# A graph attention layer on one core: one small buffer declared after the transposed adjacency instead of before it

## The chip, the cores and the metric

The kernel runs on one core of a Trainium2 chip. The metric is the device time of one execution in microseconds (us); lower is better. The core has five engines with queues of their own: TensorE (PE; its weight loads are listed as PEld), VectorE (DVE), ScalarE (ACT), GpSimd (POOL) and SyncE (SP, which here issues all DMAs). SBUF is the memory on the core, 128 partitions wide; PSUM holds what TensorE sums.

## The reference

For 32 graphs of 512 nodes with 1024 features (float32), 16 heads of 64 features each:

```
Wh  = x @ W                                    # 512 x 1024 per graph
e   = leaky_relu(Wh . a_first + Wh . a_second) # one number per node and head
att = softmax(where(adj == 0, -9e15, e)) * adj # 512 x 512 per head
out = layernorm(x + elu(att @ Wh))             # over the 1024 features
```

The score e depends only on the row, not on the neighbour, so all kept entries of a row of the softmax have one value for a head. The product with att is therefore the plain product adj @ Wh, with each row scaled by one coefficient for each head.

## The kernel before

One pass of the program treats one graph, called a batch: 32 batches, written as the first two, a loop over pairs of them, and the last two. A batch has T = 4 row tiles (t) of 128 nodes and C = 2 column halves (c) of 512 features.

TensorE does two stages for a batch. The projection (`wh_unit`, L426, matmul on L445) runs 8 units, one for each tile and half; a unit sums 8 slices of features (k), each in three passes, since x and W are split into a high and a low part to keep float32's precision: xT_hi with w_hi, xT_hi with w_lo, xT_lo with w_hi. That is 24 matmuls a unit and 192 a batch, each 128x128 weights (a slice of xT_hi or xT_lo) and 512 moving columns (of w_hi or w_lo). The aggregation (`agg_unit`, L449, matmul on L469) runs 8 units too; a unit sums over 4 tiles of neighbours (j), in two passes with the same weights: `adjT[:, t, j, :]` with wh_hi and with wh_lo. That is 8 matmuls a unit and 64 a batch. All units take turns on four PSUM banks, so a unit waits until the one four before it has been read.

VectorE forms wh_lo (L688) and the product with a (L693), sums it to scores (L700), counts neighbours (L711), works out the coefficient of each row (`coefs`, L746; coef on L784), scales the aggregated rows into v_sb (`scale`, L787, L796), finishes elu (L805), and takes the row statistics (L815, L826). It joins the two 16-bit planes of the transposed x into x_joined (L680) and forms xT_lo (L665). ScalarE forms wh_hi (L575), xT_hi (L517), the planes of x (L527), the exponentials (L585, L588), the normalised rows (L593), and adjT (`keep_adj`, L560, L564) as float32r from the transposed adjacency adjT_b. POOL adds x (L345) and works out the factors of the layer norm (L352 to L361). SP issues the loads, the stores and the transposing DMAs: turning (the planes of x, L245) and adjT_b (the adjacency, L241).

The order is written out by hand with semaphores. For this change the waits around the aggregation count: a unit among the first four waits for VectorE's product of the projection's unit in that bank, the first tile's units wait for each wh_lo, and the last four wait for the scale of the unit four before (v_done). The first scale waits for coef.

Buffers lie in SBUF in the order of their declaration, each starting at the next multiple of 32 bytes. Ahead of the kernel's own lie 16384 bytes for descriptors and four constants of 32 bytes each, so w_hi starts 128 bytes past a multiple of 256. w_hi, w_lo, x_sb, xT_hi, xT_lo, wh_hi, wh_lo, adj_int, adj_b and adjT_b have sizes that are multiples of 256 bytes and so start 128 past a multiple of 256 as well. Then come five small ones of 32 bytes each:

```python
        size = sb("size", [P, T], F32)
        size_max = sb("size_max", [P, T], F32)
        size_top = sb("size_top", [P, 1], F32)
        size_all = sb("size_all", [P, 1], F32)
        wide_flag = sb("wide_flag", [P, 1], I32)
        adjT = sb("adjT", [P, T, T, P], F32R)
```

128 + 5 x 32 = 288, so adjT (L80) starts 32 bytes past a multiple of 256 (at byte 172320), and so do x_joined, turning, v_sb, p_sb, prod, a_sum, seen, squares and ident, which follow it. A slice `adjT[:, t, j, :]` is 512 bytes of each partition. wide_flag is written once, at the end (L380), and read once by each engine.

Of the kernel before, what the change touches and what calls it, by code (L numbers as in the profile page):

```python
# [23 lines left out]
I32 = mybir.dt.int32  # L24
# [6 lines left out]
P = 128  # L31
# [8 lines left out]
def gat_resnorm(nc: bass.Bass, x, adj, W, a, out):  # L40
# [13 lines left out]
    with ExitStack() as ctx:  # L54
        def sb(name, shape, dt):
            return ctx.enter_context(nc.sbuf_tensor(name, shape, dt))
# [19 lines left out]
        size_max = sb("size_max", [P, T], F32)  # L76
        size_top = sb("size_top", [P, 1], F32)
        size_all = sb("size_all", [P, 1], F32)
        wide_flag = sb("wide_flag", [P, 1], I32)
        adjT = sb("adjT", [P, T, T, P], F32R)  # L80
        x_joined = sb("x_joined", [P, K, P], F32)
        turning = sb("turning", [P, 2, D], F32)
# [4 lines left out]
        seen = sb("seen", [P, N], U8)  # L87
        squares = sb("squares", [P, N], BF16)
        ident = sb("ident", [P, P], F32)
        zero = sb("zero", [P, 1], F32)  # L90
        eps = sb("eps", [P, 1], F32)
        minus_half = sb("minus_half", [P, 1], F32)
# [855 lines left out]
```

## Time and profile before

| | us |
|---|---|
| three executions, median (lowest to highest) | 1976.11 (1975.05 to 1978.82) |
| the profiled execution, first to last instruction (its span) | 1972.2 |
| median less that span | 3.9 |
| TensorE busy with matmuls in it | 1895.2 |
| VectorE, ScalarE, POOL busy in it | 1616.3, 1173.0, 646.1 |

The span is that of one execution under the profiler; what lies around it (launch and end) isn't in it, and no time of that execution other than its span is given. Busy time counts an engine's instructions, and matmuls overlap in it. In the rows, L469 is line 469 of the kernel, `out<-in` names the tiles written and read.

### The profile page before, as it was taken

To read this page: it belongs to the slowest core of one execution; us is meant where nothing else is said; L and a number is where in the kernel's file an instruction comes from. 1 tells how busy PE (TensorE), PEld (TensorE's weight loads), DVE (VectorE), ACT (ScalarE), POOL (GpSimd) and SP (SyncE) were. 2 spreads that over 40 slices of the span, in tenths; PEclk is the share of its full clock that TensorE was granted. 3 is DMA by queue.
4 is the path that set the end of the run, shared out by engine and by line. 5 is a ranking of instruction groups with operands and counts; after the bars stand their busy time and mean duration, and the time that the engine had idled before them with its cause. 6 is when DMAs were issued, how large, how long until landed. Compare 5 with 4: busy or idle time off the path is not lost.

```text
span 1972.2 us, 27306 instructions
## 1 busy us (share of the span) xinstructions
PE 1895.2 (96%) x8208; PEld 1538.2 (78%) x8208; DVE 1616.3 (82%) x2799; ACT 1173.0 (59%) x1583; POOL 646.1 (33%) x650
## 2 busy tenths in 40 slices
PE   8999999999999999999999999999999999999993
PEld 7877787777877778877778877778777788777782
DVE  6878887888888888878888888888888888888875
ACT  6555665566655566655666655666655666555653
POOL 0232332333333233333334333333332343333343
PEclk9999999999999999999999999999999999999996
DMA  7454544445444545444454445454444554445531
GB/s 222 112 123 141 140 120 120 120 141 138 130 124 122 140 134 138 130 120 120 141 138 132 131 122 134 141 138 120 130 119 134 141 137 127 120 130 141 139 97 55
DMA packets 389488, 256.28 MB, mean 130 GB/s; under 512 B 338128, under 2 KB 338128, under 8 KB 389328
## 3 DMA queue, kind: packets, MB, share of 16 engines
q1 hardware_dynamic: 389456, 255.91, 47.0%
q8 instruction: 13, 0.21, 0.0%
q14 instruction: 19, 0.16, 0.0%
HBM read 105.91 MB, written 67.11 MB: 88 GB/s over the span
## 4 chain that ended last, share of the span: by engine, by line
PE 35%; DVE 21%; DMA 11%; issue 11%; POOL 10%; ACT 8%; SPq 3%; DVEq 1%; ACTq 0%; POOLq 0%
PE units L445 20%; PE units L469 15%; DMA turning<-turning 9%; ACT turning L527 5%; POOL rstd L355 4%; DVE xT_lo L665 4%; DVE wh_lo L688 3%; DVE prod L693 3%; POOL var_eps L352 3%; ACT wh_hi L575 2%; DMA x_sb<-in_x 2%; DVE seen L711 2%; SPq L245 2%; DVE stats L815 2%; POOL shift L361 1%
## 5 line engine op out<-in xcount | busy, mean ns | idle before, releaser
L445 PE MATMUL units<-w_hi,xT_hi 128*128 128x512 f32 x2048 | 798.3, 390 | 2.1 <-DVE w_lo L909 2.1
L445 PE MATMUL units<-w_hi,xT_lo 128*128 128x512 f32 x2048 | 798.2, 390 | 0.0
L445 PE MATMUL units<-w_lo,xT_hi 128*128 128x512 f32 x2048 | 798.2, 390 | 0.0
L445 PEld LDWEIGHTS units<-w_hi,xT_hi 128*128 128x128 f32 x2048 | 385.1, 188 | 82.8 <-DVE xT_lo L665 2.5
L445 PEld LDWEIGHTS units<-w_hi,xT_lo 128*128 128x128 f32 x2048 | 385.0, 188 | 80.7
L445 PEld LDWEIGHTS units<-w_lo,xT_hi 128*128 128x128 f32 x2048 | 385.1, 188 | 80.4
L469 PE MATMUL units<-wh_hi,adjT 128*128 128x512 f32 x1024 | 411.7, 402 | 36.7 <-DVE v_sb L796 20.9
L345 POOL TENSOR_TENSOR x_sb<-p_sb,x_sb 128x1024 f32<-128x1024 f32 x127 | 329.7, 2596 | 311.0 <-DVE p_sb L805 310.6
L469 PE MATMUL units<-wh_lo,adjT 128*128 128x512 f32 x1024 | 405.3, 396 | 0.0
L352 POOL TENSOR_TENSOR var_eps<-mean_var,eps 128x1 f32<-128x1 f32 x128 | 83.3, 650 | 962.8 <-DVE mean_var L826 962.8
L665 DVE TENSOR_TENSOR xT_lo<-x_joined,xT_hi 128x512 fp32r<-128x512 f32 x252 | 303.0, 1245 | 0.4
L688 DVE TENSOR_TENSOR wh_lo<-units,wh_hi 128x512 fp32r<-128x512 f32 x256 | 175.2, 684 | 152.9 <-ACT wh_hi L575 152.8
L517 ACT ACTIVATE xT_hi<-x_joined 128x512 fp32r<-128x512 f32 x252 | 155.2, 630 | 207.7 <-DVE x_joined L680 202.2
L469 PEld LDWEIGHTS units<-wh_hi,adjT 128*128 128x128 f32 x1024 | 192.7, 188 | 107.3 <-DVE v_sb L796 34.3
L575 ACT ACTIVATE wh_hi<-units 128x512 fp32r<-128x512 f32 x256 | 150.4, 587 | 201.8 <-PE units L445 201.1
L593 ACT ACTIVATE x_sb<-x_sb,shift,rstd 128x1024 f32<-128x1024 f32 x128 | 159.1, 1243 | 160.5 <-POOL shift L361 160.5
L527 ACT ACTIVATE turning<-x_sb 128x2048 uint16<-128x2048 uint16 x126 | 239.4, 1900 | 3.9 <-DMA x_sb<-in_x 3.9
L796 DVE TENSOR_TENSOR v_sb<-units,coef 128x512 f32<-128x512 f32 x256 | 169.2, 682 | 86.8 <-PE units L469 81.6
L469 PEld LDWEIGHTS units<-wh_lo,adjT 128*128 128x128 f32 x1024 | 192.9, 188 | 44.1
L680 DVE COPY x_joined<-turning 128x1024 uint16<-128x1024 uint16 x252 | 172.8, 741 | 44.4 <-DMA turning<-turning 44.4
L700 DVE TENSOR_REDUCE e_row<-prod 128x8 f32<-128x512 f32 x256 | 175.7, 686 | 17.8
L693 DVE TENSOR_TENSOR prod<-units,a_sum 128x512 f32<-128x512 f32 x256 | 174.1, 680 | 0.0
(55 smaller groups left out, 1366.4 us busy)
## 6 DMA issues: line engine op xcount, KB each, us to landing
x_sb<-in_x SPq DMA_DIRECT2D x128, 512.0 KB, 3.4
out<-x_sb SPq DMA_DIRECT2D x128, 512.0 KB, 2.6
adj_int<-in_adj SPq DMA_DIRECT2D x128, 256.0 KB, 2.8
v_sb<-in_W SPq DMA_DIRECT2D x8, 256.0 KB, 6.5
x_sb<-in_W SPq DMA_DIRECT2D x8, 256.0 KB, 7.1
adjT_b<-adj_b SPq DMA_TRANSPOSE x128, 2.5
turning<-turning SPq DMA_TRANSPOSE x126, 4.5
p_sb<-in_a SPq DMA_DIRECT2D x1, 1024.0 KB, 10.3
```

The source lines that it names most:

```text
L345: pool.tensor_tensor(x_sb[:, s, t, :], p_sb[:, t % 2, :], x_sb[:, s, t, :], ALU.add).then_inc(res_done, 1)
L445: mm = pe.matmul(bank, xs[:, t % 2, k, :], ws[:, k, cols(c)], start=(k == 0 and i == 0), stop=(k == K - 1 and i == 2))
L469: mm = pe.matmul(bank, *pair, start=(j == 0 and i == 0), stop=(j == T - 1 and i == 1))
L527: act.activation(x_planes.rearrange("p (h d) -> p h d", h=2), x_sb[:, s, t, :].bitcast(U16).rearrange("p (d h) -> p h d", h=2), ACT.Identi ...
L575: act.activation(wh_hi[:, t, cols(c)], units[:, u % R, :], ACT.Identity).then_inc(wh_hi_done, 1)
L593: act.activation(x_sb[:, s, t, :], x_sb[:, s, t, :], ACT.Identity, bias=shift[:, t:t + 1], scale=rstd[:, t:t + 1]).then_inc(normed, 1)
L665: dve.tensor_tensor(xT_lo[:, t % 2, KC * c:KC * (c + 1), :], source, xT_hi[:, t % 2, KC * c:KC * (c + 1), :].bitcast(F32), ALU.subtract).t ...
L680: dve.tensor_copy(words.rearrange("p (m h) -> p h m", h=2), planes[:, :, BANK * c:BANK * (c + 1)]).then_inc(joined, 1)
L688: dve.tensor_tensor(wh_lo[:, t, cols(c)], units[:, u % R, :], wh_hi[:, t, cols(c)].bitcast(F32), ALU.subtract).then_inc(wh_lo_done, 1)
L693: dve.tensor_tensor(prod[:, :].rearrange("p (h f) -> p h f", f=F), units[:, u % R, :].rearrange("p (h f) -> p h f", f=F), a_sum[:, HC * c: ...
L700: dve.tensor_reduce(e_row[:, t, HC * c:HC * (c + 1)], prod[:, :].rearrange("p (h f) -> p h f", f=F), AX.X, ALU.add).then_inc(e_done, 1)
L796: dve.tensor_tensor(v_sb[:, t, cols(c)].rearrange("p (h f) -> p h f", f=F), units[:, a_unit % R, :].rearrange("p (h f) -> p h f", f=F), co ...
```

## The change

wide_flag is declared after ident instead of ahead of adjT. adjT then starts at 128 + 4 x 32 = 256, a multiple of 256 bytes (byte 172288). The nine buffers behind it, x_joined to ident, move by the same 32 bytes, also to multiples of 256. Nothing else is changed: zero and all that follow it stay where they were.

```diff
         size_max = sb("size_max", [P, T], F32)
         size_top = sb("size_top", [P, 1], F32)
         size_all = sb("size_all", [P, 1], F32)
-        wide_flag = sb("wide_flag", [P, 1], I32)
         adjT = sb("adjT", [P, T, T, P], F32R)
         x_joined = sb("x_joined", [P, K, P], F32)
         turning = sb("turning", [P, 2, D], F32)
...
         seen = sb("seen", [P, N], U8)
         squares = sb("squares", [P, N], BF16)
         ident = sb("ident", [P, P], F32)
+        wide_flag = sb("wide_flag", [P, 1], I32)
         zero = sb("zero", [P, 1], F32)
```

## Rows read from the trace of the kernel before

**Rows 1.** The page's head, and TensorE's granted clock in 40 slices (9: full).

```profile
span 1972.2 us, 27306 instructions
...
PEclk9999999999999999999999999999999999999996
```

**Rows 2.** Groups by line: TensorE's matmuls and weight loads (busy us, mean ns | idle).

```profile
L445 PE MATMUL units<-w_hi,xT_hi 128*128 128x512 f32 x2048 | 798.3, 390 | 2.1 <-DVE w_lo L909 2.1
...
L469 PE MATMUL units<-wh_lo,adjT 128*128 128x512 f32 x1024 | 405.3, 396 | 0.0
...
L445 PEld LDWEIGHTS units<-w_hi,xT_lo 128*128 128x128 f32 x2048 | 385.0, 188 | 80.7
...
L469 PEld LDWEIGHTS units<-wh_lo,adjT 128*128 128x128 f32 x1024 | 192.9, 188 | 44.1
```

**Rows 3.** Timeline of TensorE (start us, us), projection: first and last of 71 matmuls.

```profile
1000.05 0.39 PE L445 MATMUL units<-w_hi,xT_hi 128*128 128x512 f32 x1
...
1015.91 0.39 PE L445 MATMUL units<-w_lo,xT_hi 128*128 128x512 f32 x1
```

**Rows 4.** Timeline of TensorE: aggregation, first and last of 28; tenth matmul after it.

```profile
1031.79 0.39 PE L469 MATMUL units<-wh_hi,adjT 128*128 128x512 f32 x1
...
1038.09 0.39 PE L469 MATMUL units<-wh_lo,adjT 128*128 128x512 f32 x1
...
1040.39 0.39 PE L445 MATMUL units<-w_hi,xT_hi 128*128 128x512 f32 x1
```

**Rows 5.** Waits: who waited for whom, us in total, times, longest us.

```profile
DVE x_joined L680 <- DMA turning<-turning: 44.4, 39, 3.2
...
PEld units L469 <- DVE v_sb L796: 34.3, 31, 1.2
...
PEld units L469 <- DVE wh_lo L688: 29.2, 32, 2.8
```

**Rows 6.** The chain that ended last (start us, us), around one aggregation.

```profile
1030.74 7.73 PE units L469 x32
1038.48 5.49 PE units L445 x24
```

**Rows 7.** Timeline of VectorE around the same aggregation, idle time in brackets.

```profile
1029.58 0.22 DVE L784 TENSOR_TENSOR coef<-powers,z_sum 128x64 f32<-128x64 f32 x1
...
1038.51 0.69 DVE L796 TENSOR_TENSOR v_sb<-units,coef 128x512 f32<-128x512 f32 x1 [1.17 <-PE units L469]
1039.12 1.38 DVE L680 COPY x_joined<-turning 128x1024 uint16<-128x1024 uint16 x2
```

**Rows 8.** Groups by line: work on buffers that start at 32 or 128 past.

```profile
L345 POOL TENSOR_TENSOR x_sb<-p_sb,x_sb 128x1024 f32<-128x1024 f32 x127 | 329.7, 2596 | 311.0 <-DVE p_sb L805 310.6
L665 DVE TENSOR_TENSOR xT_lo<-x_joined,xT_hi 128x512 fp32r<-128x512 f32 x252 | 303.0, 1245 | 0.4
...
L909 DVE TENSOR_TENSOR w_lo<-x_sb,w_hi 128x512 fp32r<-128x512 f32 x8 | 5.4, 691 | 0.0
...
L909 DVE TENSOR_TENSOR w_lo<-v_sb,w_hi 128x512 fp32r<-128x512 f32 x8 | 5.2, 689 | 1.9 <-ACT w_hi L641 1.9
L641 ACT ACTIVATE w_hi<-x_sb 128x512 fp32r<-128x512 f32 x8 | 5.1, 633 | 0.4
L641 ACT ACTIVATE w_hi<-v_sb 128x512 fp32r<-128x512 f32 x8 | 4.9, 629 | 0.9 <-DMA v_sb<-in_W 0.7
```

**Rows 9.** DMA queues from 1001.8 to 1002.9 us: turning's transpose alone.

```profile
DMA packets 1121, 0.29 MB, mean 261 GB/s; under 512 B 1121, under 2 KB 1121, under 8 KB 1121
...
q1 hardware_dynamic: 1121, 0.29, 122.3%
```

**Rows 10.** DMA queues from 1004.1 to 1005.4 us: adj_b's transpose alone.

```profile
DMA packets 544, 0.13 MB, mean 101 GB/s; under 512 B 544, under 2 KB 544, under 8 KB 544
...
q1 hardware_dynamic: 544, 0.13, 50.7%
```

**Rows 11.** DMA issues: median us from issue to landing.

```profile
turning<-turning SPq DMA_TRANSPOSE x126, 4.5
```

## The prediction

> **What bounds the kernel now.** I read the page's head first: TensorE is busy nearly all of the 1972.2 us span, at the full clock (2.4 GHz) except in the last slice [rows 1]. That says only that its queue is seldom empty, so next come the groups by line. The projection's matmul (L445) takes 390 ns and the aggregation's second pass (L469) 396 ns, for one shape and type, while both weight loads take 188 ns [rows 2]. The records of matmuls overlap, so the real price is the distance from one start to the next, and the reader is to take that from the timeline. In the projection, 71 matmuls from 1000.05 to 1015.91 us have 70 distances: 15.86 / 70 = 226.6 ns [rows 3]. In the aggregation, 28 matmuls from 1031.79 to 1038.09 us have 27: 6.30 / 27 = 233.3 ns [rows 4]. So the aggregation pays 6.7 ns more for each matmul, with no wait inside the stretch.
>
> The two stages issue the same pair (a 128x128 weight load, then a 512 column matmul into a rotating bank). Moving operands w_hi, w_lo, wh_hi, wh_lo and the projection's weights xT_hi, xT_lo all start 128 past a multiple of 256 bytes. The one thing in the addresses that differs is the aggregation's weights: adjT starts 32 past one. That is my reason to hold the start of adjT for the cause; it is a difference found, not yet a cause shown.
>
> The batch has a period of some 60 us: 192 projection matmuls (43.5 us), 64 of aggregation (14.9 us) and stalls. The waits say where these are. TensorE's weight loads stand for wh_lo once in each of 32 batches (29.2 us) and for v_sb in 31 (34.3 us) [rows 5]. The first is at the end of the first two aggregation units, whose operand VectorE is late with. The second is ahead of the fifth unit, which reuses the bank of the first and so waits until VectorE has scaled that one (1.1 us a time). VectorE gets to that scale only after coef, at 1029.58 us for one batch [rows 7], the end of its own chain from the last wh_lo. In the chain of waits the 32 matmuls of units five to eight are on the path (7.73 us from 1030.74 us), then the projection's first unit of the next batch (5.49 us) [rows 6]. VectorE stands for TensorE there (1.17 us ahead of the scale at 1038.51 us), and goes on to the next batch's work at 1039.12 us, right after it [rows 7].
>
> **The change, part by part.** (a) adjT goes from 32 past a multiple of 256 bytes to a multiple of it. The trace has no weights at exactly a multiple of 256. The nearest row is the projection's, weights at 128 past, a multiple of 64: 226.6 ns. Bounds for the new distance of the aggregation: 226.6 ns if its start was the cause, 233.3 ns if not. I take 226.6, as everything else in the pair is alike: 6.7 ns less for each.
>
> (b) What of it is on the path. Units one to four (32 matmuls, 0.21 us a batch, 6.9 us in all) gain nothing: what they save is spent in the wait ahead of the fifth unit, whose end VectorE's chain sets, and that wait grows from about 1.1 us to about 1.3 us. Units five to eight (32 matmuls) are on the path: 32 x 6.7 = 214 ns a batch, 32 batches: 6.9 us. If VectorE's chain did not stand there, the first half would count too, and the bound is twice this, 13.8 us.
>
> (c) Behind each aggregation the projection starts slowly: from the last aggregation matmul at 1038.09 us to the tenth after it at 1040.39 us [rows 4] are 2.30 us against 10 x 226.6 = 2.27 us, 0.03 us more; the chain's piece of 24 such matmuls is 5.49 us [rows 6] against 24 x 226.6 = 5.44 us, 0.05 us more. Bounds: it stays (0), or goes with its cause (31 times 0.03 to 0.05 us). It follows the aggregation, so I let it go, at 0.045 us: 1.4 us.
>
> (d) What is late next. When units five to eight end 214 ns earlier, the last scale, the join of x_joined and the projection of the next batch all start earlier by as much, since they wait for nothing else at that point [rows 7]. Later in the projection the chain runs through ScalarE, the transposing DMA, VectorE and POOL, each released by an event of the same batch; these move as one. The loads of x and of the adjacency have whole batches of lead.
>
> (e) The move takes nine more buffers along, x_joined to ident (L81 to L89), also from 32 past to multiples of 256. What reads or writes them on ScalarE and VectorE shows no price for the old start: w_hi<-v_sb (32 past) 629 ns and w_hi<-x_sb (128 past) 633 ns, w_lo<-v_sb 689 ns and w_lo<-x_sb 691 ns, 8 each [rows 8]. POOL's add of p_sb into x_sb (2596 ns) has no twin at another start. POOL itself idles 311 us before it, but beside it VectorE's xT_lo takes 1245 ns on the mean where the same subtraction without POOL at work took 690 ns, so a quicker add could give VectorE up to 252 x 0.555 = 140 us, and a slower one cost it as much [rows 8]. Between nothing and that I take 0, by the four rows of the same group that show no difference for a start 32 past. The transposing DMA is the third rival. No instruction, semaphore or DMA is added; wide_flag is written once, at the end.
>
> Sum: 6.9 + 1.4 = 8.3 us off the span, 1972.2 to 1963.9 us. The median of the three runs, 1976.11 us, lies 3.9 us above the span, which holds only first to last instruction; I take the saving off the median: 1967.8 us.
>
> **Rivals.** First, nothing changes: the 6.7 ns come from something else of the aggregation (the same weights loaded twice running, a bank changed every 8 matmuls instead of 24). For it: the weight load itself takes 188 ns in both stages [rows 2], where a slow read would be looked for, and the slow start of (c) falls on weights that start 128 past. Against it: the stretch of 28 runs over three changes of bank and the distance stays even [rows 4], and the moving operand alternates between two buffers in both stages. Time: 1976.1 us, within 2 us. The Trainium skill, SBUF — State Buffer, Specifications (TRN2), speaks for this rival: by its account SBUF has 16-byte cachelines, and 32 past a multiple of 64 is as whole a start in these as a multiple of 256. By that rule the sum would be 0; the two distances don't agree with it, unless the cause lies elsewhere.
>
> Second, slower: what counts is how weights and moving operand lie to each other. In the projection both start 128 past (226.6 ns); in the aggregation now 32 against 128 (233.3 ns); after the change 0 against 128, half of 256 apart, may be worse still. Price: one more step of 6.7 ns on the 32 matmuls of the path, 6.9 us, 1983.0 us; it decides from 3.95 / 1024 = 3.9 ns a matmul. Against it: no row shows a third distance, and a weight load takes 188 ns, a matmul's turn 227, so the two reads don't keep step.
>
> Third, faster than I say: the transposes of turning (L245) go faster from a whole 256. VectorE stands 44.4 us for them, 39 times [rows 5]. A tenth off the 4.5 us would give 0.45 us [rows 11] at each of these, 39 x 0.45 = 17.6 us on top: 1950 us. Against it: packets of 256 bytes cost the same from 32 past as from 128 past. While turning alone moves, 122.3% of 16 engines for 1.1 us over 1121 packets is 19.2 ns [rows 9]; while adj_b's does, 50.7% for 1.3 us over 544 is 19.4 ns [rows 10]. The Trainium skill, DMA: Bandwidth & Descriptors, How a descriptor splits into AXI transactions, says a descriptor off a 256-byte start fetches from the boundary below; by its count a 256-byte read takes 9 beats at 32 past, 12 at 128 past, 8 at a whole one. The packets agree with each other and not with 9 against 12.
>
> **How the numbers follow.** My forecast has 0.63: the likeliest case, 1967.8 us, own range 1961 (the first half counts too) to 1970.5 us (a slow start that stays, less of the second half). Nothing changes 0.23, slower 0.08, faster by the transposes 0.06. The range of 8 in 10 reaches from the forecast's low end into the first rival: 1961 to 1977.5 us; slower and transposes lie outside it. A run here can tell 0.2% (4 us) from no change. Faster by over that: 0.63 + 0.06, less a little for a saving that half shows: 0.67; within it 0.24; slower 0.09.
>
> **What would show it.** In the changed trace the aggregation's starts are 226.7 ns apart, its mean falls from 396 to about 390 ns, and 32 matmuls of it in the chain take 7.5 instead of 7.73 us. The wait for v_sb grows by some 6 us from 34.3 us. The projection's slow start goes. ScalarE's and VectorE's groups stay to 1%, the transposes land in 4.5 us [rows 11]. I am wrong if the distance stays at 233 ns (first rival), rises (second), or if it falls and the saving of units five to eight comes back as a longer wait for wh_lo, which would mean that VectorE's chain and not TensorE's end sets the batch's period.

## The result, and the profile after

Twenty runs of each kernel, side by side: 1971.49 us after the change (1966.99 to 1974.74) against 1974.86 us before it (1971.64 to 1978.82), a ratio of 0.9982 [0.9975, 0.9988]. A later repeat (e8 below) gave 1.0001 [0.9992, 1.001]; the two intervals don't overlap. The trace, read below, accounts for some 1.5 us, 0.08%. Two more kernels below (e1 and e6) put adjT as far from wh_hi, modulo 256 bytes, as the changed kernel does; their ratios are 0.9992 and 0.9989. The four ratios lie about 0.9991, near what the trace accounts for, but one interval is too narrow for what varies between measurements. So the change is worth between nothing and 0.2%. The 8.3 us of the sum did not come.

The profile after has a span 4.0 us shorter:

```profile
span 1968.2 us, 27306 instructions
```

This is no measure of the gain. From 177.4 to 180.8 us of the profile before, TensorE's granted clock was 0.50, its level of 1.2 GHz, after TensorE had been busy for 69.0 of the 70 us from 100 to 170 us. The profile after has 1.00 in the same 3.4 us, with TensorE busy for 69.2 of those 70 us. By half the pace such a stretch loses up to 1.7 us (an estimate), and nine of the fourteen profiles have one, with quick and slow distances alike; the prediction's "full clock except in the last slice" passes over it. The first four batches, among which it lies, took 247.3 us in the profile before and 244.8 us in this one, and 243.5 to 247.2 us in the other profiles, whatever the edit. The mean period of batches 4 to 30 fell from 60.129 to 60.093 us, 36 ns, but one profile's mean period doesn't carry that either: in the three kernels below that have before's distances it spreads from 60.074 to 60.163 us. So I take the distances themselves, over all batches.

TensorE's timeline around the same aggregation as in [rows 4] (start us, us): first and last of 28 aggregation matmuls in one stretch, and the tenth matmul behind them.

```profile
1027.77 0.40 PE L469 MATMUL units<-wh_hi,adjT 128*128 128x512 f32 x1
...
1034.04 0.40 PE L469 MATMUL units<-wh_lo,adjT 128*128 128x512 f32 x1
...
1036.31 0.39 PE L445 MATMUL units<-w_hi,xT_hi 128*128 128x512 f32 x1
```

6.27 / 27 = 232.2 ns, where it was 233.3 ns and the forecast 226.7 ns. The ten distances behind take 2.27 us, the quick pace, where they took 2.30 us. Over units five to eight of all 32 batches the mean distance from one start to the next is 232.5 ns (before: 233.4 ns), and the projection's slow start, the time that its first 24 matmuls take beyond 24 x 226.67 ns, is 22 ns on the mean (before: 42 ns). So a batch is shorter by 32 x 0.9 + 20 = 49 ns, 1.5 us in all.

Groups by line (busy us, mean ns of one | idle before), the ones that answer to [rows 2] and [rows 8]:

```profile
L445 PE MATMUL units<-w_hi,xT_lo 128*128 128x512 f32 x2048 | 797.8, 390 | 0.0
L469 PE MATMUL units<-wh_lo,adjT 128*128 128x512 f32 x1024 | 403.4, 394 | 0.0
L469 PEld LDWEIGHTS units<-wh_lo,adjT 128*128 128x128 f32 x1024 | 192.8, 188 | 42.0
L345 POOL TENSOR_TENSOR x_sb<-p_sb,x_sb 128x1024 f32<-128x1024 f32 x127 | 329.0, 2591 | 309.3 <-DVE p_sb L805 308.9
L665 DVE TENSOR_TENSOR xT_lo<-x_joined,xT_hi 128x512 fp32r<-128x512 f32 x252 | 302.6, 1242 | 0.4
L909 DVE TENSOR_TENSOR w_lo<-x_sb,w_hi 128x512 fp32r<-128x512 f32 x8 | 5.3, 690 | 0.1
L909 DVE TENSOR_TENSOR w_lo<-v_sb,w_hi 128x512 fp32r<-128x512 f32 x8 | 5.1, 687 | 1.8 <-ACT w_hi L641 1.8
```

The aggregation's mean went from 396 to 394 ns, not to 390. The mean times of ScalarE's and VectorE's groups stay within 1%; of POOL's, three small ones move by 1 to 14% (L352, L361, L358). The waits (who for whom, us in total, times, longest us) and the landing of turning stay too [rows 5, 11]; the wait for v_sb was to grow by some 6 us and grew by 0.5:

```profile
PEld units L469 <- DVE v_sb L796: 34.8, 31, 1.2
PEld units L469 <- DVE wh_lo L688: 28.5, 31, 2.8
```

```profile
turning<-turning SPq DMA_TRANSPOSE x126, 4.5
```

In the chain of waits (start us, us) the 32 matmuls of units five to eight take 7.71 us, where [rows 6] had 7.73 and the forecast 7.5:

```profile
1026.72 7.71 PE units L469 x32
1034.43 10.89 PE units L445 x48
```

### The profile page after: what moved, and what is told of

Read it like the earlier page. It is cut to its first block, busy times and chain, and to the rows that moved or that the text cites. A ratio compares the mean times of both kernels' runs of the same rounds, so it can differ in the third digit from the quotient of the medians.

```text
span 1968.2 us, 27306 instructions
## 1 busy us (share of the span) xinstructions
PE 1890.9 (96%) x8208; PEld 1537.8 (78%) x8208; DVE 1615.6 (82%) x2799; ACT 1173.3 (60%) x1583; POOL 644.9 (33%) x650
## 4 chain that ended last, share of the span: by engine, by line
PE 37%; DVE 22%; issue 12%; POOL 11%; DMA 8%; ACT 7%; SPq 2%; DVEq 1%; ACTq 0%; POOLq 0%
PE units L445 21%; PE units L469 16%; DMA turning<-turning 7%; POOL rstd L355 4%; DVE prod L693 4%; DVE xT_lo L665 4%; DVE wh_lo L688 4%; POOL var_eps L352 4%; ACT turning L527 4%; ACT wh_hi L575 3%; DVE seen L711 2%; DVE stats L815 2%; POOL shift L361 2%; DMA x_sb<-in_x 2%; DVE v_sb L796 1%
## 5 line engine op out<-in xcount | busy, mean ns | idle before, releaser
L352 POOL TENSOR_TENSOR var_eps<-mean_var,eps 128x1 f32<-128x1 f32 x128 | 84.2, 658 | 962.4 <-DVE mean_var L826 962.4
```

The lines of the kernel that those rows point to most:

```text
L352: pool.tensor_tensor(var_eps[:, t:t + 1], mean_var[:, t, 1:2], eps[:, :], ALU.add).then_inc(eps_done, 1)
```

## The experiments

Three readings of the 6.7 ns were open. In what follows, distance is the time from one matmul's start to the next, and lie is how far apart two buffers' addresses are. *Start*: the residue of adjT's own start, modulo 256 bytes, counts. *Lie*: what counts is how far the weights start from the moving operand, modulo 256 bytes (adjT minus wh_hi, or xT_hi minus w_hi), as in the second rival, whatever the sign of its price. *Stage*: something else of the aggregation, the first rival. All kernels have before's instructions and differ in declarations alone, but for e10, which has them in another order. Pads are buffers that nothing uses. The table gives, from each trace, the mean distance over units five to eight (the last 29 of 31 distances in each of 32 batches), the mean slow start of the projection (none is given for e7, whose projection is slow throughout), and the period of batches 4 to 30; the ratio is to before's runs on the same chip.

| kernel | adjT mod 256 | adjT minus wh_hi | distance, ns | slow start, ns | period, us | ratio [95%] |
|---|---|---|---|---|---|---|
| before | 32 | 160 | 233.4 | 42 | 60.129 | |
| after | 0 | 128 | 232.5 | 22 | 60.093 | 0.9982 [0.9975, 0.9988] |
| e8, after again | 0 | 128 | 232.7 | 20 | 60.137 | 1.0001 [0.9992, 1.001] |
| e1, adjT alone | 0 | 128 | 232.4 | 10 | 59.982 | 0.9992 [0.9983, 1.0001] |
| e2, others alone | 32 | 160 | 233.4 | 40 | 60.163 | 1.0004 [0.9995, 1.0013] |
| e3 | 128 | 0 | 227.5 | 0 | 59.912 | 0.9971 [0.9962, 0.998] |
| e4 | 64 | 192 | 229.0 | 9 | 60.014 | 0.9971 [0.996, 0.9983] |
| e5, large ones at 0 | 0 | 0 | 227.7 | 0 | 60.060 | 0.996 [0.9946, 0.9973] |
| e6, large ones at 0 | 128 | 128 | 232.4 | 14 | 60.025 | 0.9989 [0.9979, 0.9999] |
| e7, projection at 128 | 128 | 0 | 227.4 | – | 60.247 | 1.0012 [1.0003, 1.0022] |
| e9, declared early | 128 | 0 | 227.5 | 0 | 59.904 | 0.9969 [0.9958, 0.998] |
| e10, pass by pass | 32 | 160 | 233.4 | 39 | 60.074 | 1.0002 [0.9993, 1.001] |
| e11 | 160 | 32 | 233.3 | 12 | 60.104 | one run |
| e12 | 192 | 64 | 233.3 | 21 | 60.145 | one run |

**e1 and e2: the change in two parts.** e1 moves adjT alone, e2 the nine other buffers alone.

```diff
@@ e1
-        wide_flag = sb("wide_flag", [P, 1], I32)
         adjT = sb("adjT", [P, T, T, P], F32R)
+        wide_flag = sb("wide_flag", [P, 1], I32)
@@ e2
         adjT = sb("adjT", [P, T, T, P], F32R)
+        pad_others = sb("pad_others", [P, 56], F32)
```

> adjT alone at a multiple of 256; wide_flag stands right behind it, so the nine buffers from x_joined to ident are back at 32 past. If adjT's start brought the measured 0.18%, this run has it all: ratio 0.998, starts in the aggregation mostly 232.4 ns apart as in the changed kernel. If the nine others brought it (the transposes of turning above all), ratio 1.000, though the distances of the aggregation are those of the changed kernel.

> The nine buffers from x_joined to ident at multiples of 256, adjT at 32 past as before. If adjT's start is the cause, ratio 1.000 and 233.3 ns in the aggregation. If the nine others are, ratio 0.998 and 233.3 ns.

e1's distance is that of after, e2's that of before. e1's ratio, 0.9992 [0.9983, 1.0001], is neither the 0.998 nor clearly the 1.000 of the expectation; it is what the trace of after gives. The nine buffers bring nothing that can be told from noise: e2's time is 1.0004 of before's, turning still lands in 4.5 us, and POOL's add, in e2's groups by line, takes 2606 ns against 2596 [rows 8].

```profile
L346 POOL TENSOR_TENSOR x_sb<-p_sb,x_sb 128x1024 f32<-128x1024 f32 x127 | 330.9, 2606 | 309.3 <-DVE p_sb L806 309.0
```

**e3 and e4: adjT at 128 and at 64 past.** The others stay where before has them.

```diff
+        pad_adjT = sb("pad_adjT", [P, 24], F32)   # e4: 8
         adjT = sb("adjT", [P, T, T, P], F32R)
+        pad_rest = sb("pad_rest", [P, 40], F32)   # e4: 56
```

> adjT at 128 past a multiple of 256, where xT_hi, w_hi and wh_hi lie; the nine others at 32 past. If a start at any multiple of 64 is what counts, this is as the changed kernel: 232.4 ns, 0.998. If weights and moving operand have to lie alike, as in the projection, the aggregation falls to 226.7 ns and the ratio to 0.996. If the start counts for little and the aggregation is slow by its order of work, 232 to 234 ns and 0.998 to 1.000.

> adjT at 64 past a multiple of 256; the nine others at 32 past. If a multiple of 64 is enough: 232.4 ns and 0.998. If it is the lie to the moving operand (now 64 against 128), a third distance between 226.7 and 240 ns, other than that of 0 against 128.

At 128 past, where wh_hi starts too, the quick distance comes, and the slow start is gone. The groups by line of e3 (its lines are two further down):

```profile
L471 PE MATMUL units<-wh_lo,adjT 128*128 128x512 f32 x1024 | 400.1, 391 | 0.0
```

e4 lies between in distance: 32 x 4.4 + 33 ns a batch are 5.6 us, and 5.8 were measured. But 128, 64, 32 and 0 past give 227.5, 229.0, 233.4 and 232.5 ns, which no rule of whole multiples orders: start would have to prefer 64 to 0.

**e5 and e6: the mirror.** A pad ahead of w_hi moves all large buffers to multiples of 256. In e5 adjT goes there too, in e6 to 128 past.

```diff
+        pad_front = sb("pad_front", [P, 32], F32)  # ahead of w_hi
...
+        pad_adjT = sb("pad_adjT", [P, 24], F32)    # e6: 56
         adjT = sb("adjT", [P, T, T, P], F32R)
+        pad_rest = sb("pad_rest", [P, 8], F32)     # e6: 40
```

> Weights and moving operands of both stages at a multiple of 256, adjT too; the nine small-stage buffers at 32 past as before. If the lie of adjT to wh_hi and wh_lo sets the aggregation's distance (0 apart), it is 227 to 228 ns as with adjT at 128 among buffers at 128, and the ratio 0.997. If adjT's own start counts, a multiple of 256 gives 232.4 ns again and 0.999.

> The mirror image of the changed kernel: the large buffers at a multiple of 256, adjT at 128 past one. If the lie counts (128 apart), 232.4 ns and a ratio of 0.999; if adjT's own start counts, 128 past gives 227.5 ns and 0.997.

The two starts change roles: at 0 the distance is now 227.7 ns, at 128 it is 232.4. Groups of e5, then of e6:

```profile
L472 PE MATMUL units<-wh_lo,adjT 128*128 128x512 f32 x1024 | 399.5, 390 | 0.0
```

```profile
L472 PE MATMUL units<-wh_lo,adjT 128*128 128x512 f32 x1024 | 404.5, 395 | 0.0
```

That settles start against lie: one start of adjT is quick or slow by where the large buffers lie. Among these, wh_hi and wh_lo are the ones that TensorE reads in the aggregation. That it is these two and not another large buffer is argued from this; the runs exclude only xT_hi and xT_lo, which e7 moves while the aggregation stays quick.

**e7: the projection made slow.** xT_hi and xT_lo go to multiples of 256, w_hi and w_lo stay 128 past; adjT and wh both start 128 past.

```diff
+        pad_xT = sb("pad_xT", [P, 32], F32)      # ahead of xT_hi
...
+        pad_wh = sb("pad_wh", [P, 32], F32)      # behind xT_lo
...
+        pad_adjT = sb("pad_adjT", [P, 24], F32)
         adjT = sb("adjT", [P, T, T, P], F32R)
+        pad_rest = sb("pad_rest", [P, 40], F32)
```

> xT_hi and xT_lo at a multiple of 256 while w_hi and w_lo stay at 128 past; adjT at 128 with wh_hi and wh_lo. If the lie of weights to moving operand sets the distance in the projection as well, its starts go from 226.7 to some 232.4 ns: 192 x 5.8 = 1.1 us a batch, of which the wait ahead of the aggregation (0.75 us a batch) may hide a part, so 12 to 36 us slower than with adjT at 128 alone, ratio 1.003 to 1.015. If the projection is fast for another reason, 226.7 ns stays and the ratio is 0.997.

Here is the timeline of TensorE in e7's projection, 49 matmuls in one stretch: 11.15 / 48 = 232.3 ns, where [rows 3] had 226.6 at the same line of the program.

```profile
1000.01 0.40 PE L449 MATMUL units<-w_hi,xT_hi 128*128 128x512 f32 x1
...
1011.16 0.40 PE L449 MATMUL units<-w_hi,xT_hi 128*128 128x512 f32 x1
```

The stages have changed places, so stage is out. Its time is 1976.56 us against 1973.66 us, a ratio of 1.0012 [1.0003, 1.0022], some 0.4% or 8 us above e3's, and 10.3 us above e5's on the same chip. That is less than the 12 to 36 us expected, and the ratio is below the 1.003: the distance was foreseen, the price not. 192 x 5.7 ns x 32 batches would be 35 us; the waits show where most of it went: 34.3 + 6.0 us, where e3 has 36.3 + 30.7. TensorE now comes later to an operand that is no longer late.

```profile
PEld units L473 <- DVE v_sb L800: 34.3, 30, 1.3
PEld units L473 <- DVE wh_lo L692: 6.0, 9, 1.4
```

**e8: the change once more.** The same file, with the kernels of e5 to e7.

> The changed kernel once more, on the same chip as the others of this call. If the nine buffers from x_joined to ident bring something beside adjT, 0.998 again, against 0.9992 for adjT alone; if not, 0.999 to 0.9995, what 32 matmuls at 0.9 ns less and a shorter slow start come to (27 + 20 ns a batch, 1.5 us).

Distance and slow start came back (232.7 and 20 ns); the 0.18% did not. With e2 this leaves no sign that the nine buffers bring anything.

**e9: the quick lie with no pad.** adjT goes ahead of adj_int, to byte 163968, 128 past; the five small buffers and all behind them stay at their residues.

```diff
+        adjT = sb("adjT", [P, T, T, P], F32R)
         adj_int = sb("adj_int", [P, 2, N], I32)
...
         wide_flag = sb("wide_flag", [P, 1], I32)
-        adjT = sb("adjT", [P, T, T, P], F32R)
         x_joined = sb("x_joined", [P, K, P], F32)
```

> No padding: adjT is declared ahead of adj_int, so it starts 128 past a multiple of 256 among the large buffers, 8448 bytes below its place in the run with adjT at 128, and the nine others stay at 32 past. If only the lie within 256 bytes counts: 227.5 ns, no slow start of the projection, ratio 0.996 to 0.998. If the far address counts too, another distance.

8448 bytes from e3's place the distance is the same. 8448 is 33 x 256, so adjT and wh_hi lie 256 apart modulo 512 in e3 and 0 apart in e9: with equal distances at both, and unequal ones at lies of 0 and 128, the period is 256 bytes among the powers of two. The time is 6.9 us under before's. e9 was not run beside the changed kernel; e5, which has the same lie, was 7.5 us quicker than e8 on the same chip. e9's timeline (28 matmuls: 6.14 / 27 = 227.4 ns), its waits and its chain:

```profile
1025.78 0.39 PE L469 MATMUL units<-wh_hi,adjT 128*128 128x512 f32 x1
...
1031.92 0.39 PE L469 MATMUL units<-wh_lo,adjT 128*128 128x512 f32 x1
...
1034.19 0.39 PE L445 MATMUL units<-w_hi,xT_hi 128*128 128x512 f32 x1
```

```profile
PEld units L469 <- DVE v_sb L796: 36.4, 31, 1.3
PEld units L469 <- DVE wh_lo L688: 33.0, 34, 3.1
```

```profile
1024.74 7.57 PE units L469 x32
1032.31 10.89 PE units L445 x48
```

**e10: no weights twice running.** Before's addresses; a unit does its four wh_hi matmuls and then its four with wh_lo, so each weight load differs from the one ahead of it.

```diff
-                for j in range(T):
-                    if t == 0:
+                for i, wh in enumerate((wh_hi, wh_lo)):
+                    for j in range(T):
+                        if t == 0 and i == 0:
...
-                    for i, wh in enumerate((wh_hi, wh_lo)):
...
-                        mm = pe.matmul(bank, *pair, start=(j == 0 and i == 0), stop=(j == T - 1 and i == 1))
+                        mm = pe.matmul(bank, *pair, start=(i == 0 and j == 0), stop=(i == 1 and j == T - 1))
```

> Addresses of the kernel before; a unit of the aggregation sums all four tiles with wh_hi and then all four with wh_lo, so the same weights are never loaded twice running. If loading the same weights twice is what makes the aggregation slow (first rival of the prediction), the distance falls towards 226.7 ns and the ratio to 0.997; if the lie of the addresses is, 233 ns and 1.000.

The distance stays at 233.4 ns: the first rival's cause is refuted. In e10's groups by line the mean is 396 ns, as in [rows 2]. All 1024 are there; the busy time is 280.8 us and not 405.3 because four of this group now follow one another and their records overlap ((3 x 233.4 + 396) / 4 x 1024 are 281 us).

```profile
L469 PE MATMUL units<-wh_lo,adjT 128*128 128x512 f32 x1024 | 280.8, 396 | 0.0
```

The two waits only change places, 51.3 us for wh_lo and 12.5 us for v_sb, 63.8 us together as before's 63.5 [rows 5].

```profile
PEld units L469 <- DVE wh_lo L688: 51.3, 50, 3.3
PEld units L469 <- DVE v_sb L796: 12.5, 29, 0.5
```

**e11 and e12: adjT 32 and 64 above wh_hi's residue.** One run each.

```diff
+        pad_adjT = sb("pad_adjT", [P, 32], F32)   # e12: 40
         adjT = sb("adjT", [P, T, T, P], F32R)
+        pad_rest = sb("pad_rest", [P, 32], F32)   # e12: 24
```

> adjT at 160 past, 32 above the residue of wh_hi and wh_lo. Distances so far by (adjT minus wh_hi) modulo 256: 0: 227.5, 128: 232.4, 160: 233.4, 192: 229.0 ns. If the price grows with how far apart the two lie around a circle of 256 bytes, 227.5 to 229 ns; if any lie that is no multiple of 64 is slow, 233 ns.

> adjT at 192 past, 64 above the residue of wh_hi and wh_lo. If the price goes by how far apart they lie whichever is ahead, 229.0 ns as at 64 below; if which is ahead counts, another distance between 227.5 and 233.4 ns.

Both are slow, 233.3 ns. e11 refutes a price that grows with how far apart the two lie, e12 one that is the same whichever is ahead: 64 below wh_hi's residue (e4) is nearly quick, and 64 above it is not.

## Why the prediction was right or wrong

1971.49 us lies inside the range of 1961 to 1977.5 us, 3.7 us above the forecast and above the forecast's own range, which ended at 1970.5 us. Of the 8.3 us of the sum 3.4 were measured at first, none in the repeat, and 1.5 stand in the trace. The first measurement's 0.18% is under the 0.2% that the prediction took as the least that a run can tell: what came is "within it", which it gave 0.24, and not "faster by over that", which it gave 0.67. Part of the nearness is luck of the base, since the forecast was taken off a median of three runs, 1976.11 us, and twenty gave 1974.86 us. The time was near for another reason than the one given.

**Step (a) failed.** It took 226.6 ns for adjT at a multiple of 256, by the projection's weights at 128 past, "as everything else in the pair is alike". The difference it had found in the addresses was two differences in one: adjT's start, and its lie to wh. The rows of before couldn't part them; the quick pair was also the pair that starts at the same residue. The term was 6.7 ns and measured 0.9 (232.5 against 233.4 ns), so 6.9 us of the sum became 0.9. The runs put in its place: 227.4 to 227.7 ns at a lie of 0 (e3, e5, e7, e9), 232.4 to 232.7 at 128 (after, e1, e6, e8), 233.3 to 233.4 at 32, 64 and 160, and 229.0 at 192. The projection follows the same rule (e7). Of the two bounds that the step named, the upper was the near one.

**Step (b)'s structure held.** Its count of 32 matmuls on the path is shown by e3, e5 and e9, where the distance did fall: 32 x 5.9 = 189 ns a batch with the slow start's 42 are 231 ns, 7.4 us in all; measured were 5.5, 7.4 and 6.9 us, where all 64 would have brought 13.4. The first half's saving, 32 x 5.9 x 32 = 6.0 us, went into waits as the step said: the two waits together are 3.5, 8.7 and 5.9 us longer than before's 63.5 us in e3, e5 and e9. It said that all of it goes to v_sb's; that one took 2.0 to 2.1 us, and wh_lo's 1.5 to 6.7.

**Step (c) was half right.** Its size was right (42 ns against 45), but 22 ns stayed. It does follow the aggregation: with the quick lie it is 0.

**Nothing contradicts steps (d) and (e).** Where the distance fell, 5.5 to 7.4 us of 7.4 came out at the end, so little else was late in its place. e2 shows nothing for the nine other buffers.

**The rivals.** The first one's time came near (after lies 3.4 us under before, and 0.1 us above it in e8), its cause did not (e7, e10). The second had the mechanism, that weights and moving operand count by their lie, and the wrong sign: 128 apart is 0.9 ns better than 160 apart, not 6.7 worse. "The two reads don't keep step" was no argument against it. The third is refuted by turning's 4.5 us. The Trainium skill, SBUF — State Buffer, Specifications (TRN2), gives SBUF 16-byte cachelines; the prediction read from it that all these starts are alike, since each is a multiple of 16. The runs, 227.4 to 233.4 ns, don't bear that reading out for the matmul's pace; it gave nearly the right time here, but for another reason.

## What to carry to other kernels

Where one of two like stages is slower by a few ns a matmul, compare the lie of weights and moving operand to each other, modulo 256 bytes, and not each buffer's start alone; then give the two the same residue, by the order of declaration where that costs no pad. Price it only on the matmuls that set the batch's end: 5.9 ns on half of the aggregation gave 0.3% here, and about as much on 192 projection matmuls cost 0.4% (e7 against e3), as the rest goes into waits. Before a difference of addresses is priced, write down every relation that differs between the two cases, and price each.

## What the runs showed of the hardware

The time from one matmul's start to the next depends on the weights' address minus the moving operand's, modulo 256 bytes, for float32r weights of 128x128 and 512 columns: 0 is quick (227.4 to 227.7 ns), 192 nearly (229.0), 32, 64, 128 and 160 are slow (232.4 to 233.4). For 0 and 128 the mirror (e3, e5, e6, after) parts this from adjT's own start; 32, 64, 160 and 192 were each run with one start, and 96 and 224 not at all. At a lie of 0 the pace settles: behind the wait ahead of unit five the first five distances counted are 229 to 233 ns, and from the eleventh on they are 226.7 (e3, e5, e9), the projection's pace; in before they stay at 233.3. The weight load's own duration says next to nothing of it: the aggregation's is 188 ns in before, after, e3 and e9, the projection's 188 ns in before and 189 in e7. A far move (8448 bytes, e3 to e9) changes nothing in the distance. Why the two reads prefer one residue, and why 64 below is better than 64 above, stays open: no run here looks inside the pair. So does the difference between the two measurements of the same change, 0.9982 and 1.0001; the traces give 0.9992. A stretch at the lower clock, as in the profile before, is worth up to 1.7 of those 3.7 us; how many of the runs had one isn't on record.
